# Second attention of a vision tower: score and max products on four strips of 32 rows, issued in turn

**Profile.** How to read it: one execution, slowest core, us unless ns; L and a number is a source line. 1 busy time by engine, 2 the same in 40 slices (tenths; PEclk the granted TensorE clock), 3 DMA queues, 4 the chain that set the end, 5 groups by cost and what they waited for, 6 DMA issues and landing times. The chain is left out here.

```text
span 1946.6 us, 44781 instructions
## 1 busy us (share of the span) xinstructions
PE 1672.6 (86%) x13211; PEld 1259.4 (65%) x13212; DVE 1220.2 (63%) x4791; ACT 1065.0 (55%) x2510; POOL 1137.9 (58%) x1040
## 2 busy tenths in 40 slices
PE   4999999984479863899999999999983999999995
PEld 2666666653356542476676676676762898988985
DVE  2899999983740003689999999999974222222321
ACT  2666666652345431567666667667651555555553
POOL 2455554431068874136666666666565677868876
PEclk8999999995579886899999999999995999999998
DMA  8989999922024333112111111111113676767774
GB/s 200 240 211 227 216 224 230 229 56 59 4 52 68 66 50 74 47 29 54 52 45 52 54 45 53 53 45 52 41 42 86 118 131 129 138 124 131 138 131 76
DMA packets 272309, 198.11 MB, mean 102 GB/s; under 512 B 27118, under 2 KB 252688, under 8 KB 272144
## 3 DMA queue, kind: packets, MB, share of 16 engines
q1 hardware_dynamic: 221072, 160.12, 32.8%
q0 software_dynamic: 49984, 35.38, 13.2%
q10 hardware_dynamic: 1088, 0.53, 0.1%
HBM read 143.33 MB, written 52.40 MB: 101 GB/s over the span
## 5 line engine op out<-in xcount | busy, mean ns | idle before, releaser
L2315 POOL DMA_INDIRECT out_dram<-r_yw,r_idx x212 | 328.5, 1550 | 116.3 <-issue 64.5
L2204 POOL DMA_INDIRECT rows_scratch<-routed_row,slot_u x256 | 251.7, 983 | 205.3 <-DVE slot_u L2155 142.1
L1877 ACT ACTIVATE a_probsT<-a_p_sc 98x392 f32<-98x392 f32 x384 | 170.5, 498 | 154.9 <-PE a_p_sc L1658 90.4
L2381 ACT ACTIVATE r_hT<-r_p_up,r_b1T 128x256 f32<-128x256 f32 x424 | 191.5, 474 | 114.8 <-PE r_p_up L2356 110.4
L2343 PEld LDWEIGHTS r_p_y<-w_all,r_hT 128*128 128x128 f32 x1696 | 223.8, 193 | 11.4 <-issue 0.3
L2343 PE MATMUL r_p_y<-w_all,r_hT 128*128 x1696 | 224.7, 276 | 0.0
L2356 PE MATMUL r_p_up<-r_xgT,r_w1e 128*128 128x256 f32 x848 | 221.6, 385 | 0.6 <-DMA r_w1e<-in_L_ffn_W_dram 0.6
L448 PE MATMUL p_embed<-pix,w_pix 96*128 96x392 f32 x512 | 209.0, 516 | 3.5 <-ACT pix L567 3.5
L2397 DVE TENSOR_TENSOR r_yb<-r_p_y,b_all 128x256 f32<-128x256 f32 x106 | 45.0, 425 | 188.7 <-PE r_p_y L2343 180.1
L1975 DVE TENSOR_REDUCE a_negmax<-a_p_max 98x2 bf16<-98x392 f32 x256 | 131.9, 555 | 41.1 <-PE a_p_max L1625 40.9
L717 POOL TENSOR_SCALAR vare<-mv 98x4 f32<-98x4 f32 x64 | 29.9, 467 | 215.5 <-DVE mv L702 196.4
(11 more groups left out here) (365 smaller groups left out, 4060.8 us busy)
## 6 DMA issues: line engine op xcount, KB each, us to landing
img<-in_x_dram SPq DMA_DIRECT2D x192, 196.0 KB, 4.2
img<-in_x_dram SPq DMA_DIRECT2D x192, 189.0 KB, 4.4
r_w1e<-in_L_ffn_W_dram SPq DMA_DIRECT2D x106, 256.0 KB
r_xg<-rows_scratch SPq DMA_DIRECT2D x106, 130.0 KB
xn_scratch<-xn SPq DMA_DIRECT2D x32, 196.0 KB
h_scratch<-h SPq DMA_DIRECT2D x32, 196.0 KB
h<-h_scratch SPq DMA_DIRECT2D x32, 196.0 KB
h3b<-h_scratch SPq DMA_DIRECT2D x32, 196.0 KB
```

What stands on the lines that cost most here:

```text
L1877: act.activation(probsT[:, u % 2, i, :], p_sc[i % 2][:, 0:2 * PAIR], ACT.Exp).then_inc(exped, 1)
L2204: pool.indirect_dma_start(rows_dram, bass.IndirectOffsetOnAxis(ap=slot_u[:, u % ROWS, c, t:t + 1], axis=0), row[:, u % ROWS, c, t, :], Non ...
L2315: pool.indirect_dma_start(acc_dram, bass.IndirectOffsetOnAxis(ap=idx[:, (k - 3) % 4, t:t + 1], axis=0), yw[:, (k - 3) % 4, t, :], None, co ...
L2381: act.activation(hT[:, (k - 1) % 2, f, :], p_up[f][:, 0:G], ACT.Silu, bias=b1T[:, bass.ds(e * FC + f, 1)]).then_inc(act_h, 1)
```

**Starting point.**

| | before |
|---|---|
| median of three runs | 1951.97 us |
| the profiled execution's own time | 1948.28 us |
| span of the profile | 1946.6 us |
| TensorE matmul busy, of the span | 1672.6 us (86%) |
| VectorE busy | 1220.2 us (63%) |
| ScalarE busy | 1065.0 us (55%) |
| GpSimd busy | 1137.9 us (58%) |

**Task.**

```python
q = _layernorm((x @ Wq.T).reshape(b, t, h, s), q_gamma, q_beta)
k = _layernorm((x @ Wk.T).reshape(b, t, h, s), k_gamma, k_beta)
v = (x @ Wv.T).reshape(b, t, h, s)
scores = jnp.einsum('bqhs,bkhs->bhqk', q, k) * scale
scores = jnp.where(cols > rows, -jnp.inf, scores)      # causal
attn = jax.nn.softmax(scores, axis=-1)
out = jnp.einsum('bhqk,bkhs->bqhs', attn, v).reshape(b, t, e)
return out @ Wo.T + bo
```

**Patch.** The 128 rows are taken in four strips of 32 (two heads each) in place of two halves of 64 (four heads each). So q_var needs two variants, not four. A pair of score banks takes two strips, and the pair of max banks issued with it takes the two others. The score products of 392 columns are cut in two of 196. Both kinds of products are generators now, and in_turn issues half of the score products, half of the max products, and then the other halves; the wait of the max products for VectorE comes with their first half.

```diff
-        LIVE = HEADS // 2
+        LIVE = 2
+        STRIP = 32
...
                 def places(i):
                     group, at = divmod(i, 4)
-                    half, two = divmod(ORDER[at], 2)
-                    return (0, None, 1)[group], slice(64 * half, 64 * half + 64), 2 * two, 2 * ORDER[at]
+                    strip = ORDER[at]
+                    return (0, None, 1)[group], slice(STRIP * strip, STRIP * (strip + 1)), 0, 2 * strip
...
-                    for both in zip(*spans):
+                    for k, both in enumerate(zip(*spans)):
                         for p, (rows, v, q0, k0, size, c) in enumerate(both):
                             pe.matmul(p_max[p][:, c:c + size], high(q_high, rows, s4, v, (q0, TILE)),
                                       high(k_high, rows, s4, (k0, size)), start=(c == 0), stop=False,
                                       skip_group_check=True)
+                        if 2 * k + 2 == len(spans[0]):
+                            yield
...
                     for x in range(2):
+                        if x:
+                            yield
                         for p in range(2):
...
-                            elif x == 0:
+                            else:
                                 o = m * PAIR
-                                pe.matmul(p_sc[p][:, 0:2 * PAIR], kT[rows, s4, o:o + TILE],
-                                          q_var[rows, s4, var:var + 2, o:o + PAIR], start=True, stop=False,
+                                pe.matmul(p_sc[p][:, x * PAIR:(x + 1) * PAIR], kT[rows, s4, o:o + TILE],
+                                          q_var[rows, s4, var + x, o:o + PAIR], start=(x == 0), stop=False,
                                           skip_group_check=True)
...
                 def scores_and_max(i, skew, j, later):
-                    if on[skew]:
-                        score_products(i, n - skew)
-                    if on[later]:
-                        max_products(j, n - later)
+                    in_turn(*([score_products(i, n - skew)] if on[skew] else []),
+                            *([max_products(j, n - later)] if on[later] else []))
                     if on[skew]:
                         score_maxima(i, n - skew)
                     if on[later]:
...
-            dve.tensor_tensor(var_of[:], head_of[:, 0:LIVE], head_of[:, LIVE:HEADS], ALU.add).then_inc(wcp, 1)
+            dve.tensor_reduce(var_of[:], head_of[:].rearrange("p (s v) -> p v s", v=LIVE), X, ALU.add
+                              ).then_inc(wcp, 1)
```

**After the run.** New time over old: 1.005, so close to no change.

The changed kernel takes 1961.09 us (median of 12 runs, 1957.15 to 1964.13) against 1952.14 us for the kernel before on the same chip: a ratio of 1.005, with a 95% interval of 1.0036 to 1.0064, so about 9 us more. (A ratio here is an estimate over the runs and can differ by about 0.001 from the quotient of the two medians.) The profiled executions differ by as much: spans of 1955.7 and 1946.6 us.

What follows compares the result with a forecast made beforehand. TensorE, busy 98%, was taken to set the second attention's pace. Of up to 1.6 us saved per unit, 0.6 to 0.7 us would arrive, times 32 about 21 us less: 1931 us, range 1908 to 1953 us.

Steps and rivals of the forecast that it cites:

- the saving of the middle rounds: Second attention, middle: 0.6 to 0.7 us less per unit, times 32 units, about 21 us.
- What TensorE saves: Calls of scores_and_max: max products run under score products, saving TensorE up to 6 x 0.27 = 1.6 us per unit.
- What of it arrives: Per unit, about 0.9 us winnable before VectorE's order sets the pace; waits return a few tenths, leaving 0.6 to 0.7 us.
- VectorE's wait of 0.9 us per unit: VectorE's wait for the max scores, 12.8 / 14 = 0.9 us per unit, taken as about what can be won.
- The way to the other side: Score products: strips no faster together than halves, VectorE wait delays half (0.37 us) twice per unit; 22 us more, slower 0.11.

**Why the prediction was wrong.**

The forecast was 21 us less, and the kernel took 9 us more. Two things failed: the saving of the middle rounds did not arrive, and at the end of the stage TensorE's granted clock stayed at half for 28 us and more, which makes the last exponentials 9.2 us late. That held clock is the main cause of the measured 9 us.

1. **What TensorE saves.** The prediction had the max products vanish under the score products, up to 0.27 us per call. They do run together: in a call without a wait the first max product starts 0.01 us after the first score product, and the stretch up to the score maxima shrinks from 1.01 to 0.84 us. So the size was 0.17 us, not 0.27, and TensorE's busy share in the middle fell from 98.1% to 95.5%. The strips alone do this: with the old order of issue and uncut products the same stretch takes 0.83 us, and with the new order on halves of 64 rows it stays 1.01 us. The Trainium skill, "TensorE: Matmul & The Clock Gate", Part 3 (Packing small matmuls), has products on different row groups run concurrently, with a measured speedup of 3.07 for four tiles of 32 rows; the starts 0.01 us apart in the trace agree with the concurrency, and no run here shows that speedup.

2. **What of it arrives.** The prediction took TensorE as the pace-setter and VectorE's wait of 0.9 us per unit as time to be won, 0.6 to 0.7 us of it. This step failed. The period of a unit was 20.87 us before and 20.87 us after. VectorE's instructions stand nearly back to back in both, with one long gap per unit: 0.91 us before, 0.87 us after. That gap ends with the max products of one call, which can't start before VectorE has emptied their two banks. Before, the wait of TensorE was short there, since score products still ran (1.27 us from VectorE's end to its next start); now the max products start at once when the banks are free, but the second half of the score products, which waited behind them, goes ahead of the products that finish the banks, and VectorE starts again after 1.23 us. What TensorE gained in the other calls it spent waiting: the wait of the max products' weight loads for VectorE's reductions grew from 11.7 to 22.7 us in 300 us, 0.8 us per unit. With 1.1 us of VectorE's busy time taken out of each unit, both kernels came to the same period again, 20.52 us. With ScalarE's four q_var writes put back in the changed kernel (62.7% to 67.9% busy) the period stayed at 20.87 us, so ScalarE's writes don't set it. A busy share of 98% did not make TensorE the limit. That the loop between TensorE and VectorE over the max banks is the limit is what the waits say; a run with another pair of max banks was not made.

3. **What the change costs: TensorE's clock at the ends of the stage.** This was not in the prediction at all, and it is the main cause of the 9 us. When the clock falls to 0.50 (1.2 GHz) near 1440 us, as the pipeline drains, the kernel before has full clock (2.4 GHz) back about 4 us later, while the changed kernel keeps the low clock to the end of the attention and its last exponentials start at 1465.0 in place of 1455.8 us; the same value products take 2.19 in place of 1.21 us. In the first rounds the low clock costs about 4 us over four units in the profile, of which 3.0 us are made up by an earlier begin of these units. The rows of the products decide it: with strips of 32 rows and the old order the kernel took 1.0045 times the time before, the changed kernel with halves of 64 rows in its first and last rounds only took 0.9993 times (0.9982 to 1.0004), and the kernel before with strips in its last two rounds only, and its four variants of q_var, took 1.0044 times. In that last kernel the profiled run was one in which the clock did not fall; that its longer runs had the held clock is read from their lower mean clocks. Over all profiles in which the clock fell near the end, it came back within about 4 us in the three with halves there and stayed low for 17 us or more in the three with strips. Why strips do this no run shows. At the start, the three kernels with strips in the first rounds show a granted clock of 0.50 or 0.51 from 810 to 814 us, and the five with halves there show 1.00, though these have stretches with TensorE no busier (2.45 to 3.12 of 4 us) than those in which the clock of the three fell (2.79 to 3.21). The Trainium skill, same page, Part 1 (The HAM clock gate), says that a monitor sets the clock by how busy TensorE has recently been; TensorE was recorded busy in 4.00 of 4.00 us in several stretches on end and the clock stayed low, so busy time as the trace records it does not tell when the clock comes back, and the measurement decides.

4. **The way to the other side.** The prediction's case for slower was the earlier wait in the middle of the score products, with strips that don't overlap, at 22 us more. The new order on halves of 64 rows is just that case: 0.12 us per unit, 3.2 us in all (ratio 1.0015, 1.0001 to 1.003). The mechanism exists, at a seventh of that size. On strips it does not show: the period is 20.86 us with either order.

**What to carry to other kernels.**

Before you count a saving on an engine that is busy 98%, look for the loop: if the other engine's instructions stand back to back except for one gap, only what ends that gap, or work taken from that engine, shortens the period. Try the parts of a change apart: here the strips hid the product, and the new order, which puts its wait in front of other products, added nothing to that and cost 0.12 us per unit where the strips were missing. And check the granted clock in the first and last rounds of a pipelined stage, where gaps are: a form of product that is equal in the steady state may keep the low clock there, and keeping the wider form in those rounds alone is a remedy (here it brought back all of the 9 us, and no more, and it needs the four variants of q_var again).

**What the runs showed of the hardware.**

- Products over 64 rows and over 32 rows, two at a time, take the same time at the full clock (0.91 us for eight records in both, at 1450 us before and 1438 us after) but differ in whether a low clock recovers near the end of the stage: in about 4 us with halves (three profiles), not within 28 us of full busy time with strips in the changed kernel, and after about 17 us in the kernel with the strips alone and in the changed kernel with less work for VectorE.
- Strips don't always bring the clock down: in the middle rounds the granted clock is 1.00 throughout, and in one run of the kernel with strips in its last rounds it stayed at 1.00 to near 1460 us. But between 802 and 810 us it fell in each of the three profiles with strips there (TensorE busy 2.79, 3.20 and 3.21 of 4 us in the stretch of the fall), and in none of the five with halves (stretches from 2.45 us up).
- All of TensorE's work runs at about half speed while the clock is held, not only the strips: eight records of score products took 1.63 in place of 0.91 us, the projection of the output 1.92 in place of 1.03 us.
- f32 products on two strips of 32 rows and bf16 products on the two others do run beside each other, into four PSUM banks: the first of each kind start 0.01 us apart.
